# Router moments taken from the rows' own, four fetch buffers, later experts and reordered loads in a two-layer attention and expert kernel

## The chip, the cores and the metric

The kernel runs as one program on one core of a Trainium2 chip. A core has five instruction streams: TensorE (PE in the rows), VectorE (DVE), ScalarE (ACT), GpSimd (POOL) and SyncE (SP), which here only starts transfers. The streams run side by side and wait for each other by semaphores; a stream runs its own instructions strictly in program order. The metric is the device time of one execution in microseconds (us), lower is better.

## The reference, cut to what matters

Two layers act on 4096 rows (2 sequences of 2048) of 256 numbers. Each layer normalises the rows and adds to them a causal attention of 16 heads and a mixture of experts with two experts per row:

```python
def _layernorm(x, axis=-1, eps=1e-05):
    m = jnp.mean(x, axis=axis, keepdims=True)
    v = jnp.var(x, axis=axis, keepdims=True)
    return (x - m) / jnp.sqrt(v + eps)
...
    def _L0_ffn_ref(h, router_w, rn_g, rn_b, w1, ln_g, ln_b, w2, on_g, on_b):
        ...
        h_norm = layer_norm(h, rn_g, rn_b)
        g = jax.nn.softmax(jnp.einsum('bsd,ed->bse', h_norm, router_w), axis=-1)
        top2_w, top2_idx = jax.lax.top_k(g, 2)
        ...
        out = jnp.sum(top2_out * top2_w[..., None], axis=-2)
        return layer_norm(out, on_g, on_b)
...
    xn = _layernorm(x, axis=-1)
    x = x + _L0_attn_ref(xn, ...) + _L0_ffn_ref(xn, ...)
    xn = _layernorm(x, axis=-1)
    x = x + _L1_attn_ref(xn, ...) + _L1_ffn_ref(xn, ...)
    return x
```

The router of layer 0 normalises rows `xn` that are already normalised. Their mean is zero, and their variance is v·r² with v the variance of `x` and r the factor 1/sqrt(v + eps) that made `xn`.

## The kernel before

The program has five stages, one after the other; in the profiled execution they begin at about 0, 173, 1393, 1587 and 2743 us.

The **first stage** (`stage_prep0`) takes the rows in eight groups of four tiles of 128 rows. In a group VectorE takes `variances` (of the next group), copies the projections out, does `normalise` for the next group, scales the queries, cuts queries and keys into three bf16 parts (`part`, L369 to L373), spreads the query parts into `QA` (L383, L386) and takes the router's moments of `xn` (`router_moments`, L331 to L337). GpSimd spreads the key parts into `KA` (L280). TensorE turns `xn` (L452), multiplies by the weights (`project`, L460) and turns `QA` and `KA` of the group before (`turn`, L474). ScalarE copies the turned rows (L413), the values (L418) and the turned queries and keys (`take_turned`, L426).

**Layer 0 and layer 1** (`stage_layer`) begin with `choose` and `Route.place` on VectorE, which find each row's two experts and its place in the experts' slots. SyncE loads row tiles (`row_x`), GpSimd scatters them to the slots (L1328, two indirect transfers a tile). Then attention and experts share TensorE. Attention of a block is four score products (L1583), four exponentials on ScalarE (L1357), a causal mask on GpSimd on the diagonal (L1315) and value products (L1600); `peaks` (L1616) come ahead of it. When the last slot's result is stored, the **combine** runs over 32 tiles of rows: GpSimd gathers two experts' results per row (L1338, two indirect transfers a tile into `pair_y`), VectorE mixes them (L1513, L1514), and in layer 0 normalises the sum: statistics (L1519 to L1522), a power on GpSimd (`orstd`, L1342), two more operations (L1528, L1529). In layer 1 the mix adds to a tile `ff_x` that SyncE loads and stores again.

All orders inside a layer are written ahead by `Plan`: lanes of steps with estimated costs are merged for each engine. An expert step may go next only while the experts' share of TensorE time is below a bound from the attention's share:

```python
limit = min(share(name) for name in ("scores", "peaks") if share(name) < 0.9999 or name == "scores")
limit = AHEAD + limit / LATEST[self.layer]
```

So `LATEST` sets at which share of the attention the experts end. The names `layer_KZ` and `layer_QT` are keys and queries of a unit (a "pair" of loads), `layer_staged` the values of a unit before they are spread.

## Time and profile before

| what | us |
|---|---|
| three runs | 2918.95, 2921.47, 2923.04 (median 2921.47) |
| the profiled execution | 2919.8, with a span of 2918.1 |
| TensorE busy in the span | 2570.7 (88%) |
| VectorE busy | 2300.2 (79%) |
| ScalarE busy | 1576.3 (54%) |
| GpSimd busy | 678.6 (23%) |

Around the span lie 1.7 us of the profiled execution. The shares are means over stages of different kinds; the rows below are read stage by stage. In a timeline row the first number is the start, the second how long the run of equal instructions took, and the bracket at the end how long the engine stood idle before it and who released it.

### The profile page before, as it was taken

What the parts mean: (1) busy time and instruction counts of PE and PEld (TensorE: products, weight loads), DVE (VectorE), ACT (ScalarE), POOL (GpSimd) and SP (SyncE); (2) the same over time, 40 slices, a digit from 0 to 9 for tenths busy, and PEclk for the clock granted to TensorE, in tenths of its full rate; (3) what the DMA queues carried; (4) which work ended last, traced back from release to release, by engine and by line L of the source; (5) the groups of instructions that cost most, each with busy time, mean ns of one, the idle gap of its engine ahead of it and who ended that gap; (6) DMA issues with size and microseconds to landing.
All of it is one profiled execution on the core that took longest, in us unless ns stands there. A gap on an engine that the chain in (4) does not pass through costs nothing. (4 is left out here: it accounts for less than half of the span.)

```text
span 2918.1 us, 50432 instructions
## 1 busy us (share of the span) xinstructions
PE 2570.7 (88%) x16541; PEld 1272.2 (44%) x16658; DVE 2300.2 (79%) x5728; ACT 1576.3 (54%) x3344; POOL 678.6 (23%) x862
## 2 busy tenths in 40 slices
PE   3548999999999999985575799999999999998699
PEld 2422454544444444421453233444454544552387
DVE  4868888888888887875487898888888888886466
ACT  1424666666766667764233145556666666666311
POOL 3247010101010101264212450000101010106554
PEclk8869999999999999998798699999999999999899
DMA  7574454534343333122696731220335352514664
GB/s 252 201 228 150 130 180 138 161 122 142 95 134 98 113 105 116 62 85 71 205 285 205 215 127 34 59 70 34 86 100 133 100 137 84 141 42 151 186 186 131
DMA packets 408909, 386.30 MB, mean 132 GB/s; under 512 B 108754, under 2 KB 362355, under 8 KB 407635
## 3 DMA queue, kind: packets, MB, share of 16 engines
q1 hardware_dynamic: 395490, 347.62, 39.4%
q0 software_dynamic: 13168, 35.55, 3.9%
q8 instruction: 132, 2.16, 0.3%
q14 instruction: 119, 0.97, 0.1%
HBM read 245.93 MB, written 137.12 MB: 131 GB/s over the span
## 5 line engine op out<-in xcount | busy, mean ns | idle before, releaser
L1357 ACT ACTIVATE layer_probs<-layer_score 128x512 f32<-128x512 f32 (+3 forms) x2560 | 1260.4, 534 | 795.5 <-PE layer_score L1583 674.7
L1436 DVE TENSOR_REDUCE layer_peaks<-layer_max 128x1 f32<-128x512 f32 x1536 | 974.6, 682 | 116.1 <-PE layer_max L1616 101.5
L1583 PE MATMUL layer_score<-layer_QT,layer_KZ 98*128 98x512 bf16 (+7 forms) x2485 | 796.8, 352 | 56.1 <-ACT layer_probs L1357 40.9
L1616 PE MATMUL layer_max<-layer_KZ,layer_QT 128*128 128x512 bf16 (+6 forms) x2518 | 763.1, 354 | 62.4 <-DMA layer_KZ<-kp 21.8
L1600 PE MATMUL layer_sums<-layer_probs,layer_V 128*32 128x512 f32 (+3 forms) x5120 | 574.2, 544 | 19.9 <-POOL layer_probs L1315 19.2
L1439 DVE CUSTOM_DVE_ANT_0 layer_max<-layer_max,layer_reach 128x128 f32<-128x128 f32 (+3 forms) x1024 | 483.4, 512 | 105.5 <-PE layer_max L1616 95.7
L1583 PEld LDWEIGHTS layer_score<-layer_QT,layer_KZ 128*128 128x128 bf16 (+1 forms) x2560 | 227.0, 97 | 522.8 <-ACT layer_probs L1357 348.6
L1315 POOL TENSOR_SCALAR_AFFINE_SELECT layer_probs<-layer_probs 128x512 f32<-128x512 f32 x256 | 164.4, 644 | 1132.9 <-ACT layer_probs L1357 1132.2
L1616 PEld LDWEIGHTS layer_max<-layer_KZ,layer_QT 128*128 128x128 bf16 (+1 forms) x2560 | 242.5, 98 | 415.7 <-DVE layer_peaks L1436 102.4
L1600 PEld LDWEIGHTS layer_sums<-layer_probs,layer_V 128*32 128x32 f32 x5120 | 118.7, 109 | 255.3 <-issue 188.1
L1685 PE MATMUL layer_work<-layer_w,layer_hT 128*128 128x256 f32 x536 | 158.6, 382 | 0.7 <-DVE layer_hn L1495 0.6
L1320 POOL TENSOR_TENSOR layer_hrstd<-layer_hve,layer_half 128x1 f32<-128x1 f32 x67 | 36.3, 541 | 507.6 <-DVE layer_hve L1489 507.5
L1338 POOL DMA_INDIRECT layer_pair_y<-ys,layer_slot_of x128 | 124.6, 973 | 102.0 <-DVE layer_acc L1514 46.5
L1439 DVE DVE_READ_ACCUMULATOR2_ANT layer_peaks<- 128x1 f32 x1024 | 142.4, 139 | 0.4
L1328 POOL DMA_INDIRECT xs<-layer_row_x,layer_slot_of x128 | 123.9, 968 | 66.2 <-DMA layer_row_x<-xn 33.4
L1667 PE MATMUL layer_work<-layer_w,layer_XT 128*128 128x512 f32 x268 | 137.5, 595 | 0.0
L2227 DVE TENSOR_TENSOR final_at<-final_prod_b,final_causal 128x1024 f32<-128x1024 f32 x64 | 75.4, 1219 | 50.6 <-PE final_prod_b L2310 50.6
L1685 PEld LDWEIGHTS layer_work<-layer_w,layer_hT 128*128 128x128 f32 x536 | 97.5, 190 | 30.5 <-issue 1.5
L1369 ACT ACTIVATE layer_hT<-layer_work,layer_ln 128x128 f32<-128x128 f32 x268 | 101.2, 466 | 6.4 <-PE layer_work L1677 4.4
L2275 ACT COPY final_yT<-final_out_b 128x256 f32<-128x256 f32 x32 | 11.9, 372 | 137.7 <-PE final_out_b L2348 137.7
L452 PE MATMUL prep_pT<-ident,prep_xn 128*128 128x128 f32 x64 | 15.7, 426 | 59.0 <-ACT prep_KT L426 37.5
L1470 DVE COPY layer_sumsT<-layer_sums 128x512 f32<-128x512 f32 x64 | 43.9, 686 | 20.0 <-PE layer_sums L1600 19.6
(282 smaller groups left out, 2766.5 us busy)
## 6 DMA issues: line engine op xcount, KB each, us to landing
layer_w<-in_L_ffn_w SPq DMA_DIRECT2D x134, 512.0 KB, 4.2
xs<-zeros SPq DMA_DIRECT2D x36, 256.0 KB, 3.8
layer_QT<-qp SPq DMA_DIRECT2D x48, 192.0 KB, 5.1
layer_KZ<-kp SPq DMA_DIRECT2D x48, 192.0 KB, 5.2
layer_eg<-in_L_ffn_experts_gate SPq DMA_DIRECT2D x72, 128.0 KB, 2.2
layer_eu<-in_L_ffn_experts_up SPq DMA_DIRECT2D x72, 128.0 KB, 2.3
layer_ed<-in_L_ffn_experts_down SPq DMA_DIRECT2D x72, 128.0 KB, 2.2
layer_slot_x<-xs SPq DMA_DIRECT2D x18, 512.0 KB, 4.7
```

The lines of the kernel that those rows point to most:

```text
L1315: nc.gpsimd.affine_select(out=edge, in_=edge, compare_op=ALU.is_ge, fill=0.0, base=0, pattern=[[0, 4], [1, P]], channel_multiplier=-1).the ...
L1328: nc.gpsimd.indirect_dma_start(d[f"xs{layer}"], at, row_x[ring][:], None).then_inc(scattered[ring], 16)
L1338: nc.gpsimd.indirect_dma_start(pair_y[t % 2][:, j, :], None, d[f"ys{layer}"], at).then_inc(gathered[t % 2], 16)
L1357: nc.scalar.activation(probs[:, m // 4 % QUADS, j, q0:TOK], score_b[m % SCORE_BANKS][:, q0:TOK], ACT.Exp)\
L1369: last = nc.scalar.activation(hT[n % 2][:, k], src[:, k * P:(k + 1) * P], ACT.Relu, bias=gain[:, 1, k:k + 1], scale=gain[:, 0, k:k + 1])
L1436: nc.vector.tensor_reduce(peaks[:, 4 * t + j, ch:ch + 1], max_b[k % MAX_BANKS][:], AX_X, ALU.max)\
L1439: nc.vector.tensor_tensor_reduce(max_b[k % MAX_BANKS][:, 0:w], max_b[k % MAX_BANKS][:, 0:w], reach[:, TOK - w:TOK], 1.0, MASKED, ALU.add, ...
L1583: nc.tensor.matmul(dst[:, q0:TOK], keys, queries, start=True, stop=True).then_inc(score_full, 1)
L1600: last = nc.tensor.matmul(sums_b[SLOT * j:SLOT * (j + 1), q0:TOK], V[u % 2][:, kt, SLOT * j:SLOT * (j + 1)], probs[:, q % QUADS, j, q0:TOK ...
L1616: nc.tensor.matmul(dst[:, 0:w], queries, keys, start=True, stop=True).then_inc(peak_full, 1)
L1667: last = nc.tensor.matmul(bank(("norm", n))[:], XT[n % 2][:, k], w1[n % WEIGHT_RING][:, k, :], start=k == 0, stop=k == KC - 1)
L1685: last = nc.tensor.matmul(bank(("slot taken", n))[:, 0:C], hT[n % 2][:, k], w2[n % WEIGHT_RING][:, k, :], start=k == 0, stop=k == PARTS - 1)
```

## The change

1. First stage: `router_moments` goes. `router_variances` forms v·r² + eps with three small VectorE operations, and GpSimd takes the router's factor from it (`router_root`). The three copies into `QA` move from VectorE to ScalarE (`spread_queries`), behind `take_turned` of the group before.
2. Start of layer 0: `choose` loses the mean term and the wait for a power of 128x32 on GpSimd (L1280).
3. Combine: `PAIR_RING` 4 in place of 2 for the gathered pairs and layer 1's `ff_x`; the statistics `omv`, `ove`, `orstd` have two buffers.
4. `LATEST` goes from 0.86 to 0.90 in layer 0 and from 0.90 to 0.93 in layer 1.
5. Start of layer 1: the values of unit 0 and four row tiles are loaded ahead of the loads of unit 1; the ones in `KZ[1]` are copied by ScalarE from `KZ[0]` and no longer set by GpSimd.

```diff
@@ stage_prep0
-            def router_moments(it, c):
-                dve.wait_ge(xn_ready, GT * it + GT)
-                for t in range(GT):
-                    c.step(nc.vector.bn_stats(stat2[:, t, :], xn[:, t, :]))
...
-                for t in range(GT):
-                    c.step(nc.vector.bn_aggr(mvg[:, t, :], stat2[:, t, :]))
...
+            def router_variances(it, c):
+                dve.wait_ge(router_taken, it + 1)
+                c.link(nc.vector.tensor_tensor(ve2[:], mv[:, :, 1], rstd[:], ALU.mult))
+                c.link(nc.vector.tensor_tensor(ve2[:], ve2[:], rstd[:], ALU.mult))
+                c.link(nc.vector.tensor_scalar(ve2[:], ve2[:], EPS_LN, None, ALU.add))
+                dve.sem_inc(router_var, 1)
...
                 dve.wait_ge(ka_ready, 1 + 3 * it)
+                dve.wait_ge(qa_ready, 1 + 3 * it)
                 c.link(nc.vector.tensor_copy(part[0][:], qk[:]))
...
+            def spread_queries(it):
+                act.wait_ge(parts_ready, it + 1)
+                act.wait_ge(turned, 1 + 4 * it)
+                act.wait_ge(q_stored, 1 + 16 * it)
+                for p in range(3):
+                    dst = QA[:, :, 9 * p:9 * p + 9].rearrange("p n (b d) -> p n b d", b=3)
+                    src = part[p][:, 0].unsqueeze(2).broadcast_to([P, GT * H, 3, D3])
+                    nc.scalar.copy(dst, src).then_inc(qa_ready, 1)
...
             with act.Fori(1, S.G) as it:
                 rows(it)
                 take_turned(it - 1)
+                spread_queries(it)
@@ plan
-LATEST = {0: 0.86, 1: 0.9}
+LATEST = {0: 0.9, 1: 0.93}
 ROWS_RING = 4
+PAIR_RING = 4
...
-        put("sp", "pair", ("pair", (1, part)), 2.5 if turns == 1 else 6.0, [], ("pair", 1, part), lands=12.0)
+        put("sp", "pair", ("pair", (1, part)), 2.5 if turns == 1 else 6.0, [] if turns == 1 else [("row", ROWS_RING - 1)],
+            ("pair", 1, part), lands=12.0)
...
-        put("pool", "gather", ("gather", (t,)), 2.6, [("slot stored", S.S0 - 1)] + done("mixed", t - 2), ("gathered", t), lands=2.5)
+        put("pool", "gather", ("gather", (t,)), 2.6, [("slot stored", S.S0 - 1)] + done("mixed", t - PAIR_RING), ("gathered", t), lands=2.5)
         put("dve", "mix", ("mix", (t,)), 0.9, [("gathered", t)] + done("normed", t - GT), ("mixed", t))
-        put("dve", "out_stats", ("out_stats", (t,)), 0.85, [("mixed", t)] + done("normed", t - 1), ("varied", t))
+        put("dve", "out_stats", ("out_stats", (t,)), 0.85, [("mixed", t)] + done("normed", t - 2), ("varied", t))
...
@@ stage_layer
-            ostat, omv, ove, orstd = sb("ostat", [P, 6]), sb("omv", [P, 2]), sb("ove", [P, 1]), sb("orstd", [P, 1])
+            ostat = sb("ostat", [P, 6])
+            omv, ove, orstd = ([sb(f"{name}{n}", [P, w]) for n in range(2)]
+                               for name, w in (("omv", 2), ("ove", 1), ("orstd", 1)))
...
             else:
+                load_values(0)
                 load_group(0)
                 load_pair(0, 1)
                 load_group(1)
...
-                pool_e.wait_ge(gate_var, 1)
-                nc.gpsimd.tensor_tensor(row[1][:], row[0][:], half[:], ALU.pow).then_inc(gate_rstd, 1)
...
-                nc.gpsimd.memset(KZ[1][M_ROWS, :, :], 1.0).then_inc(setup, 1)
...
+            if not stack:
+                act.wait_ge(setup, 1)
+                nc.scalar.copy(KZ[1][M_ROWS, :, :], KZ[0][M_ROWS, :, :]).then_inc(setup, 1)
```

What it moves shows in the engines' orders at three places. The first is the end of a group in the first stage. Before, VectorE spreads the queries (`prep_QA`) and then takes the router's moments:

```order
L373 CAST prep_part<-prep_qk 128x384
L61 ISA
L376 ISA
L377 ISA
L383 COPY prep_QA<-prep_part 128x64x9 x2
L61 ISA
L386 COPY prep_QA<-prep_part 128x64x9
L329 ISA
L331 BN_STATS prep_stat<-prep_xn 128x6 x4
```

Now ScalarE has the spread at the end of its loop, after the last of the turned keys of the group before:

```order
L423 COPY prep_QT<-prep_pT 128x1024
L422 ISA
L423 COPY prep_KT<-prep_pT 128x1024
L428 REGISTER_ALU
L429 ISA
L430 ISA
L434 COPY prep_QA<-prep_part 128x64x9 x3
```

So the copies of the next group's turned rows (L410 now, at the head of the loop) stand behind the spread on ScalarE.

The second place is GpSimd's combine of layer 0 (`pair_y` with its buffer's number, `orstd` the power of a tile). Before:

```order
L1342 TENSOR_TENSOR layer0_orstd<-layer0_ove,layer0_half 128x1
L1315 AFFINE_SELECT layer0_probs<-layer0_probs 128x4x128 x2
L1338 DMA layer0_pair_y1<-ys0,layer0_slot_of 128x256 x2
L1342 TENSOR_TENSOR layer0_orstd<-layer0_ove,layer0_half 128x1
L1338 DMA layer0_pair_y0<-ys0,layer0_slot_of 128x256 x2
```

Now the end of the same stretch reads:

```order
L1348 DMA layer0_pair_y2<-ys0,layer0_slot_of 128x256 x2
L1353 TENSOR_TENSOR layer0_orstd0<-layer0_ove0,layer0_half 128x1
L1348 DMA layer0_pair_y3<-ys0,layer0_slot_of 128x256 x2
L1353 TENSOR_TENSOR layer0_orstd1<-layer0_ove1,layer0_half 128x1
L1353 TENSOR_TENSOR layer0_orstd0<-layer0_ove0,layer0_half 128x1
L1353 TENSOR_TENSOR layer0_orstd1<-layer0_ove1,layer0_half 128x1
L1353 TENSOR_TENSOR layer0_orstd0<-layer0_ove0,layer0_half 128x1
L1325 AFFINE_SELECT layer0_probs<-layer0_probs 128x4x128 x2
```

A gather now has to wait for the mix four tiles back instead of two, the powers lag the gathers by six tiles instead of two, and the last masks stand behind the last gather. In layer 1 three masks stand behind the last gather, where before none did.

The third place is SyncE at the start of layer 1. Before, both units' loads come first, then values and rows:

```order
L1085 DMA layer_QT<-qp 16x4x1536
L1087 DMA layer_KZ<-kp 16x4x1536
L1099 DMA layer_staged<-xn 128x16x64
L1160 DMA layer_row_x<-xn 128x256 x4
L1109 DMA layer_XT<-xnT 128x2x512
L1099 DMA layer_staged<-xn 128x16x64
```

Now the four rows stand between the two units' loads (and the values further up, behind the first twelve loads):

```order
L1099 DMA layer_QT<-qp 16x4x1536
L1101 DMA layer_KZ<-kp 16x4x1536
L1123 DMA layer_XT<-xnT 128x2x512
L1175 DMA layer_row_x<-xn 128x256 x4
L1099 DMA layer_QT<-qp 16x4x512
```

In both, the rows after the first four stand behind 24 loads of experts' weights.

`LATEST` moves single products of TensorE. Counted over its order, this is what stands behind the last expert's product:

| | scores (columns) | peaks (columns) | values (columns) |
|---|---|---|---|
| layer 0 before | 196 (84992) | 36 (16896) | 204 (89088) |
| layer 0 now | 153 (66432) | 0 | 160 (69632) |
| layer 1 before | 154 (66816) | 41 (19456) | 160 (69632) |
| layer 1 now | 109 (49664) | 2 (1024) | 116 (51712) |

Masks on GpSimd from the first gather on: 20 before and 14 now in layer 0 (ten of them ahead of the last gather), 14 before and 8 now in layer 1 (five ahead).

## Rows read from the trace of the kernel before

**Rows 1.** Busy time by stretch: start:end, length, each engine's us, clock, DMA.
```profile
48.00:160.00 112.00, 67.98 (x392) 49.56 (x392) 96.34 (x296) 44.77 (x84) 30.79 (x28) 0.80 0.51 195
600.00:1000.00 400.00, 389.60 (x2340) 189.07 (x2380) 343.51 (x868) 268.49 (x604) 41.93 (x70) 1.00 0.39 119
1300.00:1350.00 50.00, 39.11 (x212) 8.83 (x212) 24.83 (x68) 35.93 (x71) 27.06 (x34) 0.97 0.25 77
```

**Rows 2.** Timeline of VectorE, first stage: start us, length us, instruction, [idle before it].
```profile
63.47 1.38 DVE L324 TENSOR_SCALAR prep_xn<-prep_x_all,prep_mv,prep_rstd 128x256 f32 x4 [0.32 <-DVE prep_qk L346]
116.48 2.45 DVE L383 COPY prep_QA<-prep_part 128x576 bf16<-128x576 bf16 x2 [0.34 <-DVE prep_part L373]
```

**Rows 3.** Timeline of ScalarE, TensorE and GpSimd in the first stage.
```profile
50.86 1.20 ACT L413 COPY prep_xnT<-prep_pT 128x256 f32<-128x256 f32 x4 [18.32 <-DMA va<-prep_va]
51.28 6.10 PE L460 MATMUL prep_pP<-prep_wp,prep_xnT 128*128 128x356 f32 x16 [0.36 <-ACT prep_xnT L413]
54.18 3.60 POOL L280 COPY prep_KA<-prep_part 128x576 bf16<-128x576 bf16 x3 [26.49 <-DVEq L375]
69.13 3.36 POOL L280 COPY prep_KA<-prep_part 128x576 bf16<-128x576 bf16 x3 [6.35 <-DVEq L375]
110.78 1.03 ACT L426 COPY prep_QT<-prep_pT 128x1024 bf16<-128x1024 bf16 x1
158.96 3.56 POOL L280 COPY prep_KA<-prep_part 128x576 bf16<-128x576 bf16 x3 [7.66 <-DVEq L375]
```

**Rows 4.** Timeline of GpSimd at the start of layer 0.
```profile
177.79 5.43 POOL L1280 TENSOR_TENSOR layer_row<-layer_row,layer_half 128x32 f32<-128x32 f32 x1 [4.44 <-DVEq L1419]
...
203.25 1.12 POOL L1328 DMA_INDIRECT xs<-layer_row_x,layer_slot_of  x1 [11.04 <-DMA layer_row_x<-xn]
```

**Rows 5.** Two products of TensorE at 1217 us, and the page's group of L1600.
```profile
1217.78 0.38 PE L1583 MATMUL layer_score<-layer_QT,layer_KZ 128*128 128x512 bf16 x1
1218.00 0.38 PE L1616 MATMUL layer_max<-layer_KZ,layer_QT 128*128 128x512 bf16 x1
...
L1600 PE MATMUL layer_sums<-layer_probs,layer_V 128*32 128x512 f32 (+3 forms) x5120 | 574.2, 544 | 19.9 <-POOL layer_probs L1315 19.2
```

**Rows 6.** GpSimd's forms, 1224 to 1374 us; first and last gather, VectorE's last instruction.
```profile
L1338 POOL DMA_INDIRECT layer_pair_y<-ys,layer_slot_of x63 | 61.9, 982 | 57.4 <-DVE layer_acc L1514 46.5 <-issue 10.9
L1342 POOL TENSOR_TENSOR layer_orstd<-layer_ove,layer_half 128x1 f32<-128x1 f32 x26 | 15.3, 588 | 2.6 <-DVE layer_ove L1522 2.2
...
1222.56 1.03 POOL L1338 DMA_INDIRECT layer_pair_y<-ys,layer_slot_of  x1 [11.23 <-DMA ys<-layer_slot_y]
...
1373.07 0.96 POOL L1338 DMA_INDIRECT layer_pair_y<-ys,layer_slot_of  x1 [0.30 <-issue]
...
1389.69 0.48 DVE L1529 SCALAR_TENSOR_TENSOR layer_fo<-layer_fo,layer_orstd,ong 128x256 f32<-128x256 f32 x1
```

**Rows 7.** Timeline of GpSimd, VectorE and TensorE at the start of layer 1.
```profile
1600.84 6.92 POOL L1299 MEMSET layer_KZ<- 2x8192 bf16 x1 [0.15 <-POOL layer_reach L1294]
1601.32 6.58 DVE L1427 TENSOR_SCALAR layer_coef<-layer_slot_x 128x256 f32<-128x256 f32 x1
1652.37 0.98 POOL L1328 DMA_INDIRECT xs<-layer_row_x,layer_slot_of  x1 [11.51 <-DMA layer_row_x<-xn]
1655.44 1.94 PE L1600 MATMUL layer_sums<-layer_probs,layer_V 128*32 128x512 f32 x8 [5.36 <-POOL layer_probs L1315]
```

**Rows 8.** GpSimd's gathers, 2628 to 2738 us; single instructions at layer 1's end.
```profile
L1338 POOL DMA_INDIRECT layer_pair_y<-ys,layer_slot_of x64 | 61.7, 963 | 33.4 <-DVE layer_ff_x L1506 19.7 <-issue 12.1 <-DMA ys<-layer_slot_y 1.4
...
2628.42 1.00 POOL L1338 DMA_INDIRECT layer_pair_y<-ys,layer_slot_of  x1 [1.42 <-DMA ys<-layer_slot_y]
...
2734.15 0.65 POOL L1315 TENSOR_SCALAR_AFFINE_SELECT layer_probs<-layer_probs 128x512 f32<-128x512 f32 x1
2736.22 0.95 POOL L1338 DMA_INDIRECT layer_pair_y<-ys,layer_slot_of  x1 [0.30 <-issue]
...
2737.85 0.42 DVE L1480 TENSOR_TENSOR layer_y<-layer_work,layer_inv 128x256 f32<-128x256 f32 x1
```

More of the change, by code:

```diff
@@ L280, in group @@
                     nc.gpsimd.tensor_copy(dst, src).then_inc(ka_ready, 1)
+                if not last:
+                    router_root(it + 1)
             pool_e.wait_ge(var_ready, 1)
             nc.gpsimd.tensor_tensor(rstd[:], ve[:], half[:, 0:GT], ALU.pow).then_inc(rstd_ready, 1)
+            router_root(0)
             with pool_e.Fori(0, S.G - 1) as it:
@@ L974, in stage_layer @@
         row_x = [sb(f"row_x{n}", [P, C]) for n in range(ROWS_RING)]
-        pair_y = [sb(f"pair_y{n}", [P, 2, C]) for n in range(2)]
+        pair_y = [sb(f"pair_y{n}", [P, 2, C])[:] for n in range(PAIR_RING if stack else 2)]
         if layer == 0:
@@ L1138, in _ @@
                     load_pair(u, part)
-                elif kind == "values":
+                elif kind == "values" and (stack or args[0]):
                     u, = args
@@ L1267, in _ @@
                 sp.wait_ge(ff_stored, 16 * S.G)
-                for n in range(2):
-                    sp.wait_ge(mix_stored[n], 16 * (S.TILES // 2))
+                for n in range(PAIR_RING):
+                    sp.wait_ge(mix_stored[n], 16 * (S.TILES // PAIR_RING))
         @block.gpsimd
@@ L2427, in build @@
         keep["scattered"] = [ctx.enter_context(nc.semaphore(f"scattered{n}")) for n in range(ROWS_RING)]
-        keep["gathered"] = [ctx.enter_context(nc.semaphore(f"gathered{n}")) for n in range(2)]
+        keep["gathered"] = [ctx.enter_context(nc.semaphore(f"gathered{n}")) for n in range(PAIR_RING)]
         for layer, stages in enumerate(STAGES):
```

110 lines of the change are left out of this document (49 added, 61 removed).

## The prediction

> **What bounds the kernel now.** I read the busy time by stretch first, because the shares over the whole span mix stages. In the first stage VectorE is the fullest engine, 96.34 of 112 us; in the middle of layer 0 TensorE is full, 389.60 of 400; in the last part of layer 0 no engine is, TensorE 39.11, ScalarE 35.93 and GpSimd 27.06 of 50 [rows 1]. So time can be won where stages begin and end, not in the middle, where TensorE's work is unchanged. Then I read the timelines at these places, and for the combine the grouped forms of GpSimd with their idle time.
>
> In the first stage VectorE goes round without a pause: two of the three copies into `QA` take 2.45 us, beside GpSimd's copies, and the normalisation of the next group waits only 0.32 us, for VectorE itself [rows 2]. In layer 0's combine GpSimd is idle for 46.5 us ahead of its gathers, until VectorE's mix frees one of the two buffers [rows 6]. From the last gather's end (1374.03) the layer still needs 16.1 us, to 1390.17 [rows 6]. In layer 1 the same wait is only 19.7 us [rows 8].
>
> **First stage.** VectorE loses 2.45 us and a third copy of that kind, and 1.39 us of statistics and what follows them [rows 2]; it gains three operations on 4 columns. It then needs under 11 us a group and no longer sets the pace. ScalarE does: the spread must wait for the parts, and the next turned rows stand behind it. I follow that loop from the moment the parts are ready, which is when GpSimd starts its copies. A ScalarE copy of 256 columns takes 0.30 us (four in 1.20) and one of 1024 columns 1.03 [rows 3]; 576 columns lie between, 0.55 on that line, so three take 1.65. From ScalarE's first copy of turned rows to the first product are 0.42 us (50.86 to 51.28), the products take 6.10 [rows 3]. Then VectorE copies the last tile out and settles, 0.75 (0.32 of it is the idle time ahead of the normalisation [rows 2], the rest an estimate for two copies). From the normalisation to the next parts are 5.66 us (63.47 to 69.13) [rows 2, 3]. Loop: 1.65 + 0.42 + 6.10 + 0.75 + 5.66 = 14.58 us. The parts of group 0 stay at 54.18, since that group waits for nothing that changes; six loops and a last one without normalisation (1.38 less) give 154.9 for the parts of group 7, against 158.96 [rows 3]. **Gain 4 us.**
>
> The unknown is ScalarE's price for the strided copy. At 0.30 each the loop is 13.8 and the gain 9; at VectorE's 1.22 each [rows 2] the loop is 16.6 and the stage loses 10. I take 0.55, because VectorE's 1.22 is measured beside GpSimd's copies of 1.2 (three in 3.60 [rows 3]) and looks like waiting for them, which ScalarE's copies nowhere show. ScalarE: Activation LUTs of the Trainium skill, in its rules for kernel authors, budgets about 0.3 us an operation and 0.83 ns an element, an estimate of 0.78 us for 576 columns; the loop would be 15.3, the stage would gain nothing, and the kernel would come to 2899. The trace's own copies stand below that budget (1.03 for 1024 columns, where it gives 1.15).
>
> **Start of layer 0.** The power of 5.43 us goes [rows 4], and VectorE no longer waits for it. At most 5.4 us can be won. But GpSimd's first scatter waits 11.04 us for a row's load [rows 4], and SyncE, which issues those loads, is busy with others; the mask and scatters behind it follow that. I take 3, between 0 and 5.4.
>
> **Later experts.** In layer 0, 43 scores and 36 peaks, 35,456 columns, move ahead of the last expert, and 19,456 value columns. A 512-column product follows the one before by 0.22 us; all value products together took 574.2 us for 1,114,112 columns in both layers [rows 5]. That is 15 + 10 = 25 us by which the last expert, and the first gather, come later: 1222.56 [rows 6] becomes 1247.5. In layer 1, 45 scores, 39 peaks and 17,920 value columns make 15 + 9 = 24 us: 2628.42 [rows 8] becomes 2652.5. The total of TensorE's work is the same and it was full, so this by itself costs nothing; the attention left behind is shorter by the same work.
>
> **The combine.** With four buffers a gather needs the mix of four tiles back. If nothing holds GpSimd, layer 0 needs 64 gathers at 0.982 and 0.30 of issue each (82.1), 25 powers at 0.588 (14.7) [rows 6] and ten masks at 0.65 [rows 8] (6.5): 103 us from 1247.5, so the last gather ends at about 1351. VectorE must keep up: its work on a tile is seven operations of 0.15 to 0.5 us, some 2.6 us (estimate) against 3.2 for GpSimd. With the 16.1 us of before behind it the layer ends at 1367, 23 us earlier. I take 20, because four masks and seven powers now follow the last gather, where six powers did.
>
> In layer 1 64 gathers at 0.963 and 0.30 make 80.8, five masks 3.3 with their gaps 4: the last gather ends at 2737.3, as before (2737.17) [rows 8]. But three masks then follow, 2.4 us, and from a last mask to the last attention output are 3.5 us more (2734.80 to 2738.27) [rows 8]: 2743.2. Before, the layer's last mix came about 3 us behind the last gather, 2740.2 (estimate from a mix at its pace). **Layer 1's end loses 3**: here the later experts eat what the buffers give.
>
> **Start of layer 1.** VectorE's coefficient product takes 6.58 us beside GpSimd's 6.92 us of ones [rows 7]; without them the routing is done up to 6 us earlier and eight scatters with it. But the next scatter waits 11.51 us for a row that SyncE loads only behind 24 weight loads, and TensorE waits 5.36 us for the mask behind that scatter [rows 7]. These loads stay where they were; what they gain is a wait of SyncE for the spread of values. I take 2, between 0 and 6. ScalarE's copy of the ones costs nothing while its products have not begun.
>
> **Sum.** −4 − 3 − 20 − 2 + 3 = −26 us on the profiled 2919.8 (span 2918.1 and 1.7 around it), which is 1.7 below the median of the three runs: 2894 by the one, 2895 by the other. I predict **2895**.
>
> **Rivals.**
> 1. *The gains are larger* (chance 0.22): ScalarE's copies at the low price (9), both starts at their upper bounds (5 and 6), layer 1's masks find their place without delay (0), layer 0 gains 23. Sum −43, 2877. For it: nothing on the path of a start but loads; against it: the row waits of 11 us [rows 4, 7].
> 2. *The spread is slow on ScalarE* (0.13): 1.22 a copy as VectorE has it. The stage loses 10 in place of gaining 4, sum −12, 2909.
> 3. *GpSimd's gathers slow down beside VectorE* (0.09). Now VectorE works while GpSimd gathers; before it mostly worked while GpSimd waited. Gathers took 0.982 in layer 0, where the mix has a coefficient product of its own, and 0.963 in layer 1 [rows 6, 8], so little of it shows. If a tile took 0.35 us more, the length of that product (estimate), layer 0 would gain 9 in place of 20: sum −15, 2906. SBUF — State Buffer of the Trainium skill, in its part on the two sides, says that GpSimd cannot write descriptors of its transfers while VectorE holds the port they share.
> 4. *Slower* (0.07): the wider ring does not free the combine, for instance because VectorE's in-order attention copies hold the mixes or the powers hold the gathers. Then each combine keeps its length and begins 25 and 24 us later, and these 49 us replace −17: sum +40, 2961. It decides from 26 us in all, 0.4 us a tile above my pace; with less the kernel stays faster. Against it: the powers now lag by six tiles.
>
> My forecast has the rest, 0.49, with its own range 2885 to 2906.
>
> **Numbers.** The range 2874 to 2912 takes in rivals 1 to 3 and leaves out the slow case and the far end of the first. 0.2% is 5.8 us, about what a measurement of this kernel can tell from no change. Slower: most of rival 4, 0.07. Same: small parts of rivals 2 and 4, 0.06. Faster 0.87.
>
> **What would show it.** The last key copies of GpSimd in the first stage near 155 and a loop of 14.6 us there, with ScalarE's spread at 0.55 a copy; layer 0's first gather some 25 us later against the layer's start, then a tile every 3.2 us, with next to no idle time for VectorE's mix; its end 20 us earlier against its start. Layer 1: the coefficient product under 1 us, the second batch of scatters at the same place within 3 us; the last gather where it was, and masks behind it. The prediction is wrong if a tile takes over 3.5 us, if the loop is above 15.7, or if layer 1's end moves by more than 8 us either way.

## The result and the profile after

The changed kernel takes 2908.92 us (median of 13 executions, 2902.01 to 2917.49) beside 2921.47 us of the kernel before on the same chip (13 executions): ratio 0.9959, interval 0.9950 to 0.9968. It is faster, by 12.5 us; 26 were predicted. The range, 2874 to 2912, holds the time.

A stage is measured here from GpSimd's first instruction in it to that of the next stage. The middle stage and layer 1 are taken together, because the border between them moved by up to 7 us between executions of the same code while their sum stayed. All values come from one profiled execution of each kernel; where kernels below share a stage's code they show what chance does: the changed first stage ended at 179.6 to 181.8 us in nine of them, the changed layer 0 took 1202.9 to 1206.3 us in five.

| us | before | changed | predicted move | measured move |
|---|---|---|---|---|
| first stage ends | 173.2 | 181.8 | -4 | +8.6 |
| layer 0 | 1222.4 | 1206.3 | -23 | -16.1 |
| middle stage and layer 1 | 1348.0 | 1347.1 | +1 | -0.9 |
| last stage | 174.4 | 174.4 | 0 | 0 |

The profiled execution took 2911.3 us (span 2909.6), 2.4 above the median; so the moves of the table add up to -8.4 us, where the medians differ by 12.5. Line numbers of the changed kernel are some 10 higher than before.

**First stage.** The busy time by stretch, which answers to [rows 1]:

```profile
core 0: us, PE busy (x) PEld busy (x) DVE busy (x) ACT busy (x) POOL busy (x), PEclk, DMA share, GB/s
48.00:160.00 112.00, 73.26 (x353) 49.68 (x354) 69.46 (x218) 52.90 (x98) 32.35 (x34) 0.70 0.51 192
600.00:1000.00 400.00, 392.18 (x2366) 188.01 (x2411) 345.69 (x882) 271.39 (x606) 42.52 (x71) 1.00 0.39 118
1300.00:1350.00 50.00, 40.55 (x207) 10.39 (x207) 38.23 (x104) 31.34 (x62) 39.24 (x46) 0.82 0.39 113
```

VectorE is down from 96.34 to 69.46 us of 112: its work did go. Yet the stage is longer, so something else sets its pace. One turn of ScalarE, then TensorE, then the first and the last key copies of GpSimd (they start when a group's parts are ready), beside [rows 3]:

```profile
87.66 2.01 ACT L434 COPY prep_QA<-prep_part 128x576 bf16<-128x576 bf16 x3 [1.95 <-DVEq L381]
89.57 1.18 ACT L410 COPY prep_xnT<-prep_pT 128x256 f32<-128x256 f32 x4
```

```profile
89.99 8.02 PE L468 MATMUL prep_pP<-prep_wp,prep_xnT 128*128 128x356 f32 x16 [2.18 <-ACT prep_xnT L410]
106.72 6.50 PE L468 MATMUL prep_pP<-prep_wp,prep_xnT 128*128 128x356 f32 x16 [2.37 <-ACT prep_xnT L410]
```

```profile
55.77 1.04 POOL L286 COPY prep_KA<-prep_part 128x576 bf16<-128x576 bf16 x1 [28.20 <-DVEq L381]
...
167.30 1.04 POOL L286 COPY prep_KA<-prep_part 128x576 bf16<-128x576 bf16 x1 [11.18 <-DVEq L381]
```

The ring that the prediction followed is there: ScalarE waits for the parts, spreads them, copies the turned rows (behind the spread), and TensorE waits 2.18 us for those. It turns in 15.9 us ((167.30 - 55.77) / 7), not in 14.6. TensorE's instructions of the stage by form:

```profile
L468 PE MATMUL prep_pP<-prep_wp,prep_xnT 128*128 128x356 f32 x112 | 52.7, 645 | 19.6 <-ACT prep_xnT L410 19.6
```

A product takes 645 ns in the mean; in the kernel before it was 544 (112 of them between 48 and 160 us; each is one of the two records in which a product of the program stands). TensorE now stands idle for 19.6 us ahead of its products, 0.4 before: 5.4 us in the first group, 2.2 to 3.0 in the other six. Its granted clock over 48 to 160 us is 0.70, 0.80 before [rows 1], a mean between its two levels (0.50 stands for 1.2 GHz, 1.00 for 2.4). Within one group of products the trace shows the two levels apart, by clock and by form:

```profile
91.00:95.00 4.00, 4.00 (x8) 2.21 (x8) 1.65 (x10) 0.37 (x1) 1.48 (x2) 0.50 0.63 234
97.00:98.00 1.00, 1.00 (x7) 0.58 (x6) 0.27 (x2) 0.37 (x1) 0.00 (x0) 1.00 0.00 0
```

```profile
L468 PE MATMUL prep_pP<-prep_wp,prep_xnT 128*128 128x356 f32 x8 | 5.0, 801 | 0.0
L468 PE MATMUL prep_pP<-prep_wp,prep_xnT 128*128 128x356 f32 x4 | 1.4, 462 | 0.0
```

A product takes 801 ns while the granted clock is 0.50 and 462 while it is 1.00; each group starts with products of 801 ns. Of the 112, 53 took over 750 ns, in the kernel before 24. TensorE is not idler as a whole (busy 73.26 us of 112, before 67.98); what is new is that the pause stands between the turning of the rows and their products.

**Layer 0.** GpSimd from the first gather to behind the last, by form; its last instructions; VectorE's last (beside [rows 6]):

```profile
L1348 POOL DMA_INDIRECT layer_pair_y<-ys,layer_slot_of x64 | 67.3, 1052 | 20.6 <-issue 15.2 <-DVE layer_acc L1523 4.5 <-DMA ys<-layer_slot_y 0.9
L1353 POOL TENSOR_TENSOR layer_orstd<-layer_ove,layer_half 128x1 f32<-128x1 f32 x27 | 16.0, 594 | 0.4
```

```profile
1365.58 1.15 POOL L1348 DMA_INDIRECT layer_pair_y<-ys,layer_slot_of  x1 [0.30 <-issue]
...
1373.40 1.42 POOL L1325 TENSOR_SCALAR_AFFINE_SELECT layer_probs<-layer_probs 128x512 f32<-128x512 f32 x2
...
1378.39 1.41 POOL L1325 TENSOR_SCALAR_AFFINE_SELECT layer_probs<-layer_probs 128x512 f32<-128x512 f32 x2
```

```profile
1383.04 0.42 DVE L1489 TENSOR_TENSOR layer_y<-layer_work,layer_inv 128x256 f32<-128x256 f32 x1
```

The wait for VectorE's mix fell from 46.5 to 4.5 us, as predicted. The first gather stands 26.9 us later against the layer's start (1076.2 from 1049.3); the last one ends at 1185.0 against it, where 1351 would have been 1177.8; masks follow until 1379.8 and the attention's last output comes at 1383.5. The layer's start (beside [rows 4]) brought little: the first scatter, 211.57, comes 29.8 us behind the layer's start, before 30.0, and TensorE's first long wait for a mask ends 48.8 us behind it, before 50.3.

```profile
211.57 1.12 POOL L1338 DMA_INDIRECT xs<-layer_row_x,layer_slot_of  x1 [20.15 <-DMA layer_row_x<-xn]
```

**Layer 1.** Beside [rows 7]: the coefficient product, TensorE's wait for the mask behind the second scatters, and the load that holds SyncE's queue in front of the weights and rows.

```profile
1590.08 0.29 DVE L1436 TENSOR_SCALAR layer_coef<-layer_slot_x 128x256 f32<-128x256 f32 x1
```

```profile
1647.29 1.94 PE L1609 MATMUL layer_sums<-layer_probs,layer_V 128*32 128x512 f32 x8 [8.78 <-POOL layer_probs L1325]
```

```profile
1611.94 10.31 SPq L1123 DMA_DIRECT2D layer_XT<-xnT  x1
```

Beside [rows 8], GpSimd's gathers by form (the two tiles in `eg` are the added buffers), the last gather, and the masks behind it:

```profile
L1348 POOL DMA_INDIRECT layer_pair_y<-ys,layer_slot_of x32 | 31.2, 975 | 14.5 <-issue 9.2 <-DMA ys<-layer_slot_y 5.3
L1348 POOL DMA_INDIRECT layer_eg<-ys,layer_slot_of x32 | 31.0, 969 | 9.3 <-issue 9.0 <-DVE layer_ff_x L1515 0.3
```

```profile
2725.04 0.94 POOL L1348 DMA_INDIRECT layer_eg<-ys,layer_slot_of  x1 [0.30 <-issue]
...
2725.98 1.97 POOL L1325 TENSOR_SCALAR_AFFINE_SELECT layer_probs<-layer_probs 128x512 f32<-128x512 f32 x3
```

The first gather stands 24.8 us later against the layer's start (24 predicted), the last ends 0.8 us later (0 predicted), and three masks follow it, as predicted.

### The profile page after: what moved, and what is told of

Its sections match the earlier page's. It is cut to its first block and busy times, and to the rows that moved or that the text cites. A ratio compares the mean times of both kernels' runs of the same rounds, so it can differ in the third digit from the quotient of the medians.

```text
span 2909.6 us, 50414 instructions
## 1 busy us (share of the span) xinstructions
PE 2584.7 (89%) x16540; PEld 1276.6 (44%) x16658; DVE 2260.8 (78%) x5653; ACT 1598.7 (55%) x3369; POOL 673.8 (23%) x868
## 5 line engine op out<-in xcount | busy, mean ns | idle before, releaser
L1625 PE MATMUL layer_max<-layer_KZ,layer_QT 128*128 128x512 bf16 (+5 forms) x2513 | 757.5, 353 | 62.5 <-DMA layer_KZ<-kp 21.8
L1609 PE MATMUL layer_sums<-layer_probs,layer_V 128*32 128x512 f32 (+3 forms) x5120 | 580.8, 550 | 34.1 <-POOL layer_probs L1325 33.2
L1348 POOL DMA_INDIRECT layer_pair_y<-ys,layer_slot_of x96 | 98.5, 1026 | 35.0 <-issue 24.3
L468 PE MATMUL prep_pP<-prep_wp,prep_xnT 128*128 128x356 f32 x128 | 60.7, 649 | 20.2 <-ACT prep_xnT L410 20.2
```

What stands on the lines that cost most here:

```text
L1348: nc.gpsimd.indirect_dma_start(pair_y[t % PAIR_RING][:, j, :], None, d[f"ys{layer}"], at)\
L1609: last = nc.tensor.matmul(sums_b[SLOT * j:SLOT * (j + 1), q0:TOK], V[u % 2][:, kt, SLOT * j:SLOT * (j + 1)], probs[:, q % QUADS, j, q0:TOK ...
L1625: nc.tensor.matmul(dst[:, 0:w], queries, keys, start=True, stop=True).then_inc(peak_full, 1)
```

## The experiments

The theories: in the first stage, that TensorE's pause in ScalarE's ring lowers its clock and stretches its products; the rivals, that they are slow whoever spreads, or because they wait for the copies one by one. In layer 0, at first, that the buffers had given the gain and that the slower gathers and the attention at the end had eaten part of it. All runs compare with the kernel before on their own chip.

**1. The spread back on VectorE.**

```
-                spread_queries(it)            (ScalarE)
+                for p in range(3):            (VectorE, behind the parts)
+                    ... nc.vector.tensor_copy(dst, src) ...
```

> The changed kernel with the query parts spread by VectorE again, the router's new arithmetic kept. Theory: in the changed kernel ScalarE's three copies stand in a ring (parts, spread, turned rows' copies, products, normalisation, parts) and TensorE waits in it, so its products take 7.5 us instead of 6.1. With the copies back VectorE sets the pace: the 14.97 us a group of before less 1.39 us of statistics plus 0.5 us for three short operations, 14.1 us. The first stage then ends 6 us earlier than before and 15 us earlier than in the changed kernel, near 167 us; the kernel takes about 2894 us. Rival: the products are slow for another reason (a lower clock, GpSimd's power), whoever spreads; then the stage stays within 3 us of 181.8 and the kernel near 2908.

Measured: 2890.51 us, ratio 0.9892 (0.9875 to 0.9908). The first stage ends at 165.4 us, a group takes 13.8 us. TensorE:

```profile
L474 PE MATMUL prep_pP<-prep_wp,prep_xnT 128*128 128x356 f32 x112 | 44.7, 564 | 0.3 <-ACT prep_xnT L418 0.3
```

The wait is gone and the products are quick again. Of the first stage's two edits the router's is a gain of some 8 us on before, and moving the spread cost 14 to 16 us, more than that gain.

**2. The spread on ScalarE, but behind the copies of the next turned rows.**

```
             with act.Fori(1, S.G) as it:
-                rows(it)
-                take_turned(it - 1)
-                spread_queries(it)
+                rows(it)                      (turned rows only)
+                spread_queries(it - 1)
+                values(it)
+                take_turned(it - 1)
```

> The changed kernel with ScalarE's spread of a group moved behind its copies of the next group's turned rows. Theory of the ring: the spread and the wait for the parts leave it; what is left is normalisation to first product 1.5 us, products 7.5, VectorE's copies 0.75, some 9.8 us, and VectorE's own 8.6 us or TensorE's 10.8 us of busy time a group come near it, so 11 to 12.5 us a group against 15.9. The first stage ends 24 to 34 us earlier, near 153 us, and the kernel takes about 2881 us. Rival: TensorE's own work at its low clock or the stores of the stage set the pace; then a group keeps more than 14.5 us and the kernel stays above 2898.

Measured: 2883.58 us, ratio 0.9864 (0.9842 to 0.9886). The stage ends at 156.2 us, a group takes 12.5 us (key copies at 54.40 and 141.73).

```profile
L472 PE MATMUL prep_pP<-prep_wp,prep_xnT 128*128 128x356 f32 x112 | 45.0, 567 | 0.4 <-ACT prep_xnT L410 0.4
```

So ScalarE can do the same work at no cost to the stage. What cost was its place in ScalarE's program, not the engine.

**3. Useless products in TensorE's pause.** The spread stays where the change put it.

```
+                for n in range(4):
+                    nc.tensor.matmul(pP[0][:, 0:NP], keep["ident"][:], wp[:, 0, :], start=True, stop=True)
                 for t in range(GT):
                     pe.wait_ge(xnT_ready, GT * it + t + 1)
```

> The changed kernel with four products more per group in the first stage, of the identity and a weight block, put between TensorE's transposes and its real products, where it stands idle for 2.2 us; they do no part of the result. Theory: TensorE's pause in the ring lowers its granted clock (0.71 there, 0.82 before) and that is why a product takes 653 ns and not 544; filled, the products of a group go back from 7.5 to 6.1 to 6.5 us, a group to about 14.7 us, and the stage ends some 8 us earlier, near 173 us; the kernel takes about 2901 us. Rival: the products are slow because they wait for ScalarE's copies of turned rows one by one, whatever the clock; then the fillers change nothing, or add up to 2 us a group where they spill over, and the stage ends at 181 to 195 us.

Measured: 2895.19 us, ratio 0.9914 (0.9897 to 0.9931), some 14 us below the changed kernel with 32 products more. The stage ends at 168.0 us, a group takes 14.1 us. TensorE by form, and the granted clock from 56 to 154 us (0.91; the changed kernel has 0.73 over 56 to 167):

```profile
L470 PE MATMUL prep_pP<-prep_wp,prep_xnT 128*128 128x356 f32 x112 | 35.0, 465 | 3.5 <-ACT prep_xnT L410 3.5
L466 PE MATMUL prep_pP<-prep_wp,ident 128*128 128x356 f32 x56 | 23.8, 582 | 0.0
```

```profile
56.00:154.00 98.00, 75.55 (x432) 53.18 (x432) 67.86 (x217) 56.87 (x105) 32.02 (x35) 0.91 0.57 214
```

(The first view covers seven groups. A product of this form stands in the record as two instructions, so 8 a group are the four fillers and 16 the eight real products.) ScalarE's copies came as in the changed kernel (the first turned row 1.90 to 1.92 us behind the start of the spread in both), TensorE alone was kept busy, and a product took 465 ns in place of 645: none of the 112 took over 750 ns, and most of the slow part now falls on the fillers (582 ns in the mean). The rival by the copies' pace falls; the clock is the cause. TensorE: Matmul & The Clock Gate of the Trainium skill (HAM oscillation) says that pauses between bursts of products bring the engine to its lower clock; the trace agrees, 0.73 against 0.91.

**4. The same fillers with the late spread.** Both changes of 2 and 3, and layer 0's mix of 7 below.

> Late spread and two-input mix with the four useless products a group in the first stage. Theory: with the late spread TensorE waits only 0.4 us in all between transposes and products, so there is little to fill; the fillers take 1.6 to 2.2 us of TensorE in its ring of products, turns, ScalarE's copies and transposes, which is 12.4 us, and the clock gives some of it back (0.84 there); the stage ends 0 to 8 us later than 153.3 us, the kernel takes 2880 to 2888 us. Rival: the clock is worth more than the fillers cost, as it was in the changed kernel; then the stage ends 3 to 8 us earlier and the kernel takes 2872 to 2877 us.

Measured: 2890.76 us, ratio 0.9883 (0.9866 to 0.9900); the stage ends at 162.7 us, against 153.3 without fillers (2879.92 us; 151.8 to 156.2 in four kernels with this first stage). Without a pause to fill, the fillers cost 9 us (6.5 to 10.9 by that span), about the upper end expected: the products are all quick here too (462 ns), but that gives back less than the fillers take.

**5. Experts at their earlier places.** `LATEST = {0: 0.86, 1: 0.9}`, four buffers kept.

> The changed kernel with the two numbers that place the experts back at 0.86 and 0.90, the four buffers kept. First theory: behind the last expert the attention is held by TensorE, ScalarE and their waits for each other, so it ends last however early the gathers come; the first gathers come 25 us earlier in each layer, the 25 us of attention left behind run at the slower pace, layer 0 ends about 10 us later and layer 1 about 4, 2921 us. Rival: GpSimd's gathers end last; then both layers end up to 15 us earlier, 2885 to 2895 us.

Measured: 2931.73 us, ratio 1.0034 (1.0022 to 1.0047): slower than before. Layer 0 takes 1208.3 us (+2, 10 were expected), the middle stage with layer 1 1368.7 (+21.5, 4 were expected). In layer 1 the last gather ends at 2710.9 and TensorE's last work for the attention at 2752.9, 42 us later. The sign fits the theory, the sizes do not.

**6. Two fetch buffers.** `PAIR_RING = 2`, later places kept.

> The changed kernel with two fetch buffers in place of four, the experts left at their later places. Theory: the buffers carry the combine; without them GpSimd waits for VectorE's mix again, the combine keeps its length of before (151 us in layer 0 from first to last gather, 109 in layer 1) and begins 25 us later in both layers, so layer 0 loses what the change won and 20 us more, and layer 1 some 20 us: 2945 to 2970 us. Rival: the later experts alone bring the mixes into step, since less attention stands among them; then the gathers wait little with two buffers too and the kernel stays within 6 us of 2909.

Measured: 2920.69 us, ratio 1.0003 (0.9989 to 1.0016). The middle stage with layer 1 takes 1362.9 us, 15.8 more, near the 20 expected. But layer 0 takes 1199.7 us: it does not need the buffers. The theory falls there. Layer 0's gathers:

```profile
L1348 POOL DMA_INDIRECT layer_pair_y<-ys,layer_slot_of x64 | 67.3, 1052 | 21.1 <-issue 14.6 <-DVE layer_acc L1523 5.6 <-DMA ys<-layer_slot_y 0.9
```

**7. The mix's first product in the two-input form.** Layer 0 only.

```
-nc.vector.tensor_scalar(acc[...], pair_y[...], route.coef[...], None, ALU.mult)
+nc.vector.scalar_tensor_tensor(acc[...], pair_y[...], route.coef[...], keep["zeros"][:], ALU.mult, ALU.add)
```

> The changed kernel with the first product of layer 0's mix as a two-input operation that adds zeros, the form that layer 1 has, where GpSimd's gathers take 0.95 to 0.97 us. In the changed kernel 24 of layer 0's 64 gathers took 1.1 to 1.25 us, and their mean was 1.052. Theory: it is this one-input product of 256 columns on VectorE that holds GpSimd; then the mean falls below 0.99, the gathers end 4 us earlier, and the kernel gains 0 to 4 us, little because the attention ends soon after. Rival: it is the statistics (24 slow gathers stand beside them more often, 0.58 against 0.25), or any work of VectorE; then the mean stays above 1.02 and the time as it is.

Measured: 2907.18 us, ratio 0.9965 (0.9950 to 0.9980); layer 0 1201.4 us. A gather's mean fell from 1052 to 1015 ns, between the two bounds, and 12 gathers in place of 24 took over 1.08 us. So the edit moves the time by less than can be told, and the trace of the changed kernel speaks against the product as the cause: 17 of its 40 quick gathers overlap it (0.94 to 1.05 us), and in the ten gathers over 1.08 us that touch it, it starts 0.97 us or more behind the gather's start, when most quick gathers are over. The 12 over 1.08 us that are left stood mostly beside the two-input operations of the normalisation. SBUF — State Buffer of the Trainium skill (its warning on VectorE and GpSimd's transfers) says that VectorE in a mode which f32 copies between SBUF tiles trigger keeps GpSimd from writing its descriptors; the trace does not show that for this product. What slows the gathers stays open.

With the late spread and this form together:

> The spread behind the turned rows' copies, and layer 0's mix with the two-input form. If the two are independent, it is the kernel with the late spread (2883.6 us) less what the mix alone gives, 2879 to 2884 us. Rival: VectorE's new form is slower by itself and holds the mix; then it is 2884 to 2888 us.

Measured: 2879.92 us, ratio 0.9875 (0.9848 to 0.9901): 3.7 us below the late spread alone, as two independent edits would give, and within the intervals.

**8. Layer 1's loads in the old order.** The rows and the first values behind the second pair of blocks.

> The changed kernel with layer 1's first loads in the order of before (rows and values behind the second pair of blocks). Theory: in the changed kernel SyncE's queue is held for 10.3 us at a load of turned rows, the weight loads and the second rows behind them come 4 us later, and TensorE waits 8.8 us where it waited 5.4. With the old order the second scatters stand 65 us behind the layer's start in place of 68.8, TensorE's wait is near 5.4 again, and layer 1 is 3 us shorter: 2906 us. Rival: TensorE's wait is made up for later, because the middle of the layer is bound by its total work and the end by gathers; then layer 1 moves by less than 1 us and the kernel stays at 2909.

Measured: 2909.66 us, ratio 0.9963 (0.9949 to 0.9976); the middle stage with layer 1 1348.7 us, 1347.1 in the changed kernel. The second scatters come 66.1 us behind the layer's start in place of 68.8, but TensorE's wait is 9.72 us and not the 5.4 of the theory. The rival's outcome holds: the order of these loads moves the end by nothing that shows.

**9. Early experts and two buffers.** `LATEST` and `PAIR_RING` both back.

> The changed kernel with both the experts' places and the two fetch buffers of before, everything else kept: the fourth corner beside the changed kernel, the one with early experts and the one with two buffers. Theory: layer 0's gain is that of the placement or of the buffers, either of them alone, and with neither it is lost; layer 0 is then within 4 us of 1220 (1222.4 before, less 1.5 to 3 for its earlier start), and layer 1 with what lies ahead of it within 2 us of 1348. With the first stage of the changed kernel that is 2921 to 2926 us. Rival: layer 0's gain comes from its other edits (earlier choice, statistics in two sets of buffers); then layer 0 stays near 1206 and the kernel near 2909.

Measured: 2901.14 us, ratio 0.9920 (0.9900 to 0.9940): 8 us below the changed kernel (11 by the two ratios). Layer 0 takes 1193.9 us, the shortest of all. Neither the buffers nor the placement is needed for its gain.

```profile
L1348 POOL DMA_INDIRECT layer_pair_y<-ys,layer_slot_of x64 | 65.0, 1016 | 33.8 <-issue 13.4 <-DMA ys<-layer_slot_y 11.2 <-DVE layer_acc L1523 9.2
```

GpSimd waits 9.2 us for the mix with the two buffers with which it waited 46.5 before. What is left of the change in the combine is the second set of statistics buffers (`omv`, `ove`, `orstd`) and the planner's rule that goes with it.

**10 to 12. One set of statistics.** With four buffers and late experts; with two and early; with two and late.

```
-put("dve", "out_stats", ..., [("mixed", t)] + done("normed", t - 2), ("varied", t))
+put("dve", "out_stats", ..., [("mixed", t)] + done("normed", t - 1), ("varied", t))
 omv, ove, orstd = one buffer each
```

> The changed kernel with one set of buffers for the combine's statistics in layer 0 in place of two (and with it the planner's rule that a tile's statistics wait for the tile before to be normalised); four fetch buffers and late experts stay. Theory: it is the second set of statistics, not the fetch buffers or the placement, that frees VectorE's mixes from GpSimd's powers; without it GpSimd waits some 40 us for the mix again and layer 0 takes 1218 to 1230 us in place of 1202 to 1206, the kernel 2921 to 2932 us. Rival: with four buffers and late experts the second set is not needed either; then layer 0 stays within 4 us of 1204 and the kernel near 2909.

> The changed kernel with the experts' places, the two fetch buffers and the one set of statistics of before, so that of layer 0's edits only those at its start are left. Theory: all of layer 0's gain but 1 to 3 us of its start goes, layer 0 takes 1218 to 1222 us against 1193.9 with the second set; the kernel 2925 to 2931 us. Rival: it is the earlier choice of experts at the start that gave the 29 us; then layer 0 stays near 1194 and the kernel near 2901.

> The changed kernel with two fetch buffers and one set of statistics, late experts kept: what the recorded prediction's slower rival described. If the second set is what frees the combine, GpSimd waits 40 us or more for mixes here, from a start that comes 25 us later; layer 0 takes 1225 to 1247 us, layer 1 what it took with two buffers (16 us more than in the changed kernel), the kernel 2940 to 2965 us. Rival: the late placement leaves so little attention among the mixes that they come in time; then layer 0 is near 1200 to 1206 and the kernel near 2921.

Measured: 2957.59 us, ratio 1.0128 (1.0111 to 1.0144); 2927.56 us, 1.0025 (1.0016 to 1.0034); 2930.71 us, 1.0031 (1.0020 to 1.0041). Layer 0's length in us, all on the changed first stage:

| layer 0 | early, two buffers | early, four | late, two | late, four |
|---|---|---|---|---|
| one set | 1220.8 | not run | 1207.6 | 1253.6 |
| two sets | 1193.9 | 1208.3 | 1199.7 | 1206.3 |

The middle stage with layer 1, where the set does not stand, is 1347.6 to 1352.3 us for early and two, 1368.7 for early and four, 1362.9 to 1365.6 for late and two, 1344.4 to 1350.9 for late and four (all kernels of this study).

With one set, early and two, the layer is as it was before but for 1.6 us (1222.4); the second set, with its rule in the planner, brings 27 us. One set with four buffers and late experts is 31 us worse than before, beyond the range expected. With late experts and two buffers one set costs only 8 us, and the kernel is 9 us below the range expected: there the rival nearly holds (1207.6 against its 1200 to 1206). In that trace the mix of a tile stands ahead of the normalisation of the tile before it (at 1301.48 and 1302.94), and GpSimd waits 1.5 us for mixes in the whole combine. So the later placement alone, by the order that the planner then writes, brings 13 us (1220.8 to 1207.6) with one set. The wait for the mix, of one set with two buffers early and of one set with four late:

```profile
L1348 POOL DMA_INDIRECT layer_pair_y<-ys,layer_slot_of x64 | 63.0, 984 | 68.4 <-DVE layer_acc L1523 46.3 <-DMA ys<-layer_slot_y 11.2 <-issue 10.9
```

```profile
L1348 POOL DMA_INDIRECT layer_pair_y<-ys,layer_slot_of x64 | 62.8, 981 | 61.0 <-DVE layer_acc L1523 48.0 <-issue 12.1 <-DMA ys<-layer_slot_y 0.9
```

One turn of the latter (four buffers), GpSimd and then VectorE:

```profile
1301.12 0.99 POOL L1348 DMA_INDIRECT layer_pair_y<-ys,layer_slot_of  x1 [2.30 <-DVE layer_acc L1523]
1302.42 0.95 POOL L1348 DMA_INDIRECT layer_pair_y<-ys,layer_slot_of  x1 [0.31 <-issue]
1303.39 0.59 POOL L1353 TENSOR_TENSOR layer_orstd<-layer_ove,layer_half 128x1 f32<-128x1 f32 x1
1306.29 0.99 POOL L1348 DMA_INDIRECT layer_pair_y<-ys,layer_slot_of  x1 [2.30 <-DVE layer_acc L1523]
```

```profile
1301.56 0.15 DVE L1531 TENSOR_SCALAR layer_ove<-layer_omv 128x1 f32<-128x1 f32 x1
1304.02 0.48 DVE L1537 SCALAR_TENSOR_TENSOR layer_fo<-layer_acc,layer_omv,ong 128x256 f32<-128x256 f32 x1 [2.31 <-POOL layer_orstd L1353]
1304.54 0.49 DVE L1538 SCALAR_TENSOR_TENSOR layer_fo<-layer_fo,layer_orstd,ong 128x256 f32<-128x256 f32 x1
1305.13 0.35 DVE L1522 TENSOR_SCALAR layer_acc<-layer_pair_y,layer_r_coef 128x256 f32<-128x256 f32 x1
1305.52 0.48 DVE L1523 SCALAR_TENSOR_TENSOR layer_acc<-layer_pair_y,layer_r_coef,layer_acc 128x256 f32<-128x256 f32 x1
```

A tile's variance is ready at 1301.71, but its power stands behind two more gathers in GpSimd's program and runs at 1303.39. VectorE waits 2.31 us for it with the normalisation, and the next mix stands behind that. GpSimd then waits 2.30 us for this mix. Two engines wait for each other in turn, 5.17 us a tile (1301.12 to 1306.29), with four fetch buffers as with two: in the kernel before the trace has the same turn, gathers at 1294.47 and 1299.63, each after 2.3 us of waiting. What breaks it is that the mix stands ahead of the normalisation that waits for the power. With a second set the statistics go ahead too, the power lags by a tile and both engines go on.

**13. Two buffers in layer 0 alone,** with the late spread and the mix of 7.

> Late spread, two-input mix, and two fetch buffers in layer 0 alone (layer 1 keeps four). Theory: with late experts layer 0's buffers are worth nothing and the denser gathers push TensorE into a lower clock (0.72 to 0.77 in places, 0.83 to 0.94 with two buffers); layer 0 is then 2 to 5 us shorter than in the kernel with late spread and two-input mix (1202.3), and the kernel takes 2875 to 2878 us. Rival: the difference of 4 us between four and two buffers was chance between executions; then 2880 us as with four.

Measured: 2879.11 us, ratio 0.9841 (0.9825 to 0.9857); layer 0 takes 1206.7 us, not the 1197 to 1200 expected. So the few microseconds between two and four buffers with late experts are within chance, as the rival said. The 14 us between them with early experts are not covered by this. This kernel has the two-input product of run 7, and yet 20 of layer 0's gathers take over 1.08 us, their mean being 1041 ns; so the form of that product does not decide how many take that long.

**14. What the runs point to.** Late spread; layer 0 with early experts, two buffers, two sets and the mix of 7; layer 1 as the change has it.

```
-LATEST = {0: 0.9, 1: 0.93}
+LATEST = {0: 0.86, 1: 0.93}
+        fetches = 2 if stack else PAIR_RING      (layer 0: two, layer 1: four)
```

> What the runs point to: spread behind the turned rows' copies; layer 0 with early experts, two fetch buffers, two sets of statistics and the two-input mix; layer 1 with late experts and four buffers. The first stage 153.3 us, layer 0 near 1194, the rest as in the kernels with late spread (1347 and 174): 2868 to 2873 us. Rival: layer 0's 1193.9 hung on the state in which the slow first stage leaves it, or the two-input mix costs there; then layer 0 stays near 1203 and the kernel at 2880.

Measured: 2875.36 us (2872.44 to 2878.51), ratio 0.9845 (0.9831 to 0.9858), 45.6 us below the kernel before and 33.6 below the changed one. The stages: 156.2, 1197.1, 1344.4 and 174.9 us. Layer 0 kept about half of what 9 promised, and by the ratio the kernel is level with 13.

## Why the prediction was right or wrong

**The step that failed is the first stage's term, "the products take 6.10".** The loop was the right one (parts, spread, turned rows, products, normalisation), the spread had nearly the predicted price (2.01 for three copies, 1.65 predicted; by ScalarE: Activation LUTs of the Trainium skill, rules for kernel authors, an estimate is 0.78 a copy, the trace has 0.67), and the 0.42 and the 6.4 us around the products were as predicted: from 89.99 + 8.02 = 98.01 to the next parts at 104.45 are 6.44, and 0.75 + 5.66 were 6.41. But the seven groups of products took 7.04, 7.70, 8.02, 6.50, 7.42, 7.89 and 8.12 us, 7.53 in the mean. That is 1.4 us a turn, 10 us over seven, which with 2 from the spread and 1.6 from a later first group is a little more than the 12.4 us by which the last parts come late (167.3 for 154.9); so +8.6 came out of -4. The loop of 15.9 is over the 15.7 that the prediction gave as a sign of being wrong. The 6.10 was read in a kernel in which TensorE went from turning the rows straight to their products, and the new order of work puts a pause of 2.2 us or more between them. Run 3 shows that the pause, through the clock, is the cause, and run 2 that the pause came from the order on ScalarE. By the profiled executions the forecast is 17.6 us off: 12.6 of it lie in the first stage and 6.9 in layer 0, and 1.9 come back in layer 1.

**Layer 0: the time was near by luck, the reason wrong.** -20 was put down to four fetch buffers, and the later placement to nothing. The runs show that four buffers alone do not free the combine (1253.6 us with one set), and that the second set of statistics does; the change needed neither buffers nor placement for that, and the two together lost 9 to 12 us (1202.9 to 1206.3 against 1193.9). The prediction saw that the powers lag by six tiles and used it only against its slower rival. Had it followed one tile of the trace through both engines, as the turn of 5.17 us above, it would have found that the gather waits not for a buffer's tile as such but for a mix behind a power behind the gather. The start gave 1.5 us in place of 3: the choice was earlier, the rows were not.

**Layer 1.** End and start together were put at +1 and came to -0.9 with the middle stage. The coefficient product fell to 0.29 us, the first scatters came 7.45 us earlier against the layer's start, the second ones 3.8 later, and run 8 shows that it does not matter. Made alone, the buffers lose 16 to 21 us here (run 5) and the later placement 11 to 18 (runs 6 and 12); together they break even, much as the prediction had it for this layer's end.

**The rivals.** The larger gains (2877) failed at the first stage, whose sign was another. The slow spread (2909) gave the measured time by another route: ScalarE's copies were not slow (0.67 us each, not 1.22), their place was bad. Gathers that slow down beside VectorE were there (1052 ns for 982, 0.14 us a tile, not 0.35), and in run 7 the time hardly moved with them. The slower one, gathers held by powers with later experts, is what run 10 shows when the second set is taken away: 1253.6 us of layer 0, 31 us above before, where the rival gave 25 for this layer. It did not come to pass in the change because of that set.

**Open.** What slows GpSimd's gathers beside VectorE, and why four buffers with early experts make layer 0 14 us longer than two. TensorE's granted clock differs there; that it is the cause is not shown, and what lowered it was not tried. Two buffers, then four:

```profile
1280.00:1310.00 30.00, 23.97 (x140) 6.27 (x132) 27.39 (x76) 20.25 (x43) 24.44 (x29) 1.00 0.40 113
1310.00:1340.00 30.00, 23.09 (x137) 5.92 (x137) 25.55 (x72) 20.61 (x42) 25.61 (x31) 1.00 0.43 123
```

```profile
1280.00:1310.00 30.00, 24.64 (x128) 5.98 (x128) 21.38 (x60) 17.36 (x37) 22.24 (x26) 0.77 0.34 102
1310.00:1340.00 30.00, 22.05 (x101) 4.74 (x103) 22.42 (x61) 18.52 (x39) 25.99 (x30) 0.80 0.40 112
```

## What to carry to other kernels

A duration of TensorE read from a trace holds only at the clock it had there; a change that puts a pause right ahead of products must price them at the lower clock too (801 ns here in place of 462). When work moves to an idle engine, its place among that engine's other steps decides: put it behind what the next group needs, not ahead of it. When a wait between two in-order engines repeats at an even period, follow one turn of it through both before adding buffers, because what breaks it may be the order in one engine's program, or a buffer of the smallest tile in the ring.

## What was not expected of the hardware

Work that does nothing made the kernel 14 us faster: four products a group in a pause of 2.2 us or more took the granted clock of the first stage from 0.73 to 0.91 and a product from 645 to 465 ns. Beside VectorE's operations GpSimd's gathers took 1.18 us where they take 0.95 alone, 24 of 64 in the changed layer 0 but 3 before and 5 of 64 in layer 1; runs 7 and 13, with one operation in another form, had 12 and 20.
